# Attention with routed experts: both heads of a pair in step, each on one column half of TensorE for P V, row sums by additions on VectorE

## What was changed

Both heads of a pair go through the 12 chunks together, one score bank for each head. The two products P V of a chunk follow each other, head 0 into output partitions 0 to 63 and head 1 into 64 to 127, and run one chunk behind the scores instead of three. V loses its columns of ones: the exponentials of a column of chunks are added up on VectorE (`add`, ten times a period, both heads in one instruction), and a product with 64 columns of ones sums them over the partitions (`row_sums`, twice a period, for each head). The normalisation takes both heads at once. Projections, head norms and gate are made two periods ahead, the maxima of both heads in eight chunks' steps of the period before, with one transpose for both. The weights of V have a buffer of their own, as has the low part of Q and K. All loops are written out.

```diff
 # tables of the order
-LAG = 3
-FIRST_MAX = (1, 3)
-MAX_ROW = (9, 9)
-SUMS = (10, 3)
-VALUES = (9, 10)
-PROJECT = (9, 10)
+ADDED = [_i for _i, _s in enumerate(STC) if _s[0] > 0]
+NA = len(ADDED)
+RING = 3
+FIRST_MAX, MAX_STEP = 2, 3
+LAST_MAX = FIRST_MAX + 2 * NC // MAX_STEP - 1
...
+PERIOD = [("aug0", 1), ("aug1", 1), ("sum1", -1), ("k0", 2), ("k1", 2), ("mx", 0), ("q0", 2), ("q1", 2),
+          ("pr0", -1), ("pr1", -1), ("sum0", 0), ("nk0", 2), ("nk1", 2), ("mgu", 0), ("nq0", 2), ("nq1", 2),
+          ("gate", 2), ("mrow", 1), ("meo", 0), ("v0", 1), ("v1", 1)]
...
 # buffers
-        PRT = sb("probs", [P, 4 * CH + CAP])
-        PR = PRT[:, 0:4 * CH].rearrange("p (i w) -> p i w", w=CH)
+        PRT = sb("probs", [P, 2 * RING * CH])
+        PR = PRT[:, :].rearrange("p (i a w) -> p i a w", a=2, w=CH)
+        PS = sb("prob_sums", [P, 2, T])
-        wraw = sb("w_raw", [P, 3 * P])
+        wraw = sb("w_raw", [P, 2 * P])
+        vraw = sb("wv_raw", [P, P])
-        LO = SQ
+        LO = sb("qk_lo", [P, 2, T])
-        V = [sb(f"v{i}", [P, TB, 2, P]) for i in range(2)]
+        V = [sb(f"v{i}", [P, TB, 2, D]) for i in range(2)]
+        ones_col = sb("ones_columns", [P, D])
...
 # TensorE
-            def values_product(n, b, a, k):
-                jb, c, q0, w, _ = STC[k]
...
-                o = AV[:, q0:q0 + w]
-                pe.wait_ge(S["probs_ready"], NC * n + k + 1)
-                mm(o, V[b][:, jb, a, :], PR[:, k % 4, 0:w], start=(jb == 0), stop=(jb == 4 * c + 3)
-                   ).then_inc(S["pv_done"], 1)
+            def values_product(s, i):
+                b = s % 2
+                jb, c, q0, w, _ = STC[i]
...
+                pe.wait_ge(S["probs_ready"], 2 * NC * s + 2 * i + 2)
+                for a in range(2):
+                    last = mm(AV[D * a:D * a + D, q0:q0 + w], V[b][:, jb, a, :], probs(s, i)[:, a, :],
+                              start=(jb == 0), stop=(jb == 4 * c + 3))
+                last.then_inc(S["pv_done"], 1)
+
+            def row_sums(s, c):
+                o = spare(f"sum{c}", s)
+                pe.wait_ge(S["sums_added"], NA * s + (HALF_ADDED if c == 0 else NA))
+                for a in range(2):
+                    last = mm(o[D * a:D * a + D, :], ones_col[:, :], PS[:, a, c * CH:(c + 1) * CH], start=True, stop=True)
+                last.then_inc(S["spare_ready"], 1)
...
             def score_chunk(...):
-                wait(pe, S["probs_ready"], NC * n + i - 1)
-                o = ST[:, i % 2, 0:w]
+                wait(pe, S["probs_ready"], 2 * NC * s + 2 * i + a - 1)
+                o = ST[:, a, 0:w]
...
+            for s in range(NPAIR):
+                nxt, prep = s + 1 < NPAIR, s + 2 < NPAIR
+                for i in range(NC):
...
+                    score_chunk(s, 0, i)
+                    score_chunk(s, 1, i)
+                    maxima = nxt and FIRST_MAX <= i <= LAST_MAX
+                    g = MAX_STEP * (i - FIRST_MAX)
+                    if maxima:
+                        max_chunk(s + 1, g)
+                    if i > 0:
+                        values_product(s, i - 1)
+                    elif s > 0:
+                        values_product(s - 1, NC - 1)
+                    if maxima:
+                        max_chunk(s + 1, g + 1)
+                    if i == 0 and nxt:
+                        bias_rows(s + 1)
+                    if i == 1 and s > 0:
+                        row_sums(s - 1, 1)
+                    if i == 2 and prep:
+                        project(s + 2, 1)
+                    if i == 3:
+                        moe_step(s, i)
+                    if i == 3 and prep:
+                        project(s + 2, 0)
+                    if i == 4 and s > 0:
+                        project_out(s - 1)
+                    if i == 5:
+                        row_sums(s, 0)
+                    if i == 6 and prep:
+                        head_norm(s + 2, 1)
+                    if i == 7:
+                        moe_step(s, i)
+                    if i == 8 and prep:
+                        head_norm(s + 2, 0)
+                    if i == 9 and prep:
+                        gate(s + 2)
+                    if maxima:
+                        max_chunk(s + 1, g + 2)
+                    if i == 10 and nxt:
+                        max_row(s + 1)
+                    if i == 10:
+                        moe_step(s, i)
+                    if i >= 10 and nxt:
+                        values(s + 1, i - 10)
...
 # ScalarE
-                fn(half, AV[D:2 * D, c * CH:(c + 1) * CH], ACT.Ln).then_inc(S["sum_ln"], 1)
+                o, free = taken(f"sum{c}", s)
+                fn(half, o, ACT.Ln).then_inc(S["sum_ln"], 1)
...
+            def exponentials(s, i):
...
+                for a in range(2):
+                    act.wait_ge(S["scores"], 2 * NC * s + 2 * i + a + 1)
+                    fn(probs(s, i)[:, a, :], ST[:, a, 0:w], ACT.Exp).then_inc(S["probs_ready"], 1)
...
 # VectorE
-                v.tensor_tensor(Y[D * a:D * a + D, half], AV[0:D, half], RL[:, half], ALU.mult
-                                ).then_inc(S["y_ready"], 1)
+                v.tensor_tensor(Y[:, half], AV[:, half], RL[:, half], ALU.mult).then_inc(S["y_ready"], 1)
+            def add(s, i):
+                jb, c, q0, w, _ = STC[i]
+                done = NA * s + ADDED.index(i)
+                if jb == 1:
+                    dve.wait_ge(S["pv_done"], NC * s + i)
+                wait(dve, S["sums_added"], done)
+                dve.wait_ge(S["probs_ready"], 2 * NC * s + 2 * i + 2)
+                sums = PS[:, :, q0:q0 + w]
+                v.tensor_tensor(sums, sums, probs(s, i), ALU.add).then_inc(S["sums_added"], 1)
...
 # and on every engine, like this one of TensorE
-            period(0, 0, "FIRST", 0)
-            with pe.Fori(0, (NPAIR // 2 - 2) // 2) as it:
-                period(2 * it + 1, 1, "MID", 0)
-                period(2 * it + 2, 0, "MID", 0)
...
+            for s in range(NPAIR):
```

More of the change, by code:

```diff
@@ L78 @@
[L78 to L97, removed]
+assert NC == len(MAXC) == 12
@@ new lines, with use @@
+ORDER = [(_n, 0) for _n in PREP + ["aug0", "aug1"]] + [(_n, 1) for _n in PREP[:-1]]
+ORDER += [("mrow", 0), ("v0", 0), ("v1", 0), ("gate", 1)]
+for _s in range(NPAIR):
+    ORDER += [(_n, _s + _d) for _n, _d in PERIOD if 0 <= _s + _d < NPAIR]
+ORDER += [("sum1", NPAIR - 1), ("pr0", NPAIR - 1), ("pr1", NPAIR - 1)] + [("ft", _g) for _g in range(4)]
+PLACE = {_u: _k for _k, _u in enumerate(ORDER)}
+assert len(PLACE) == len(ORDER)
+def use(name, p):
+    k = PLACE[name, p]
+    return k % 2, k + 1, k // 2
@@ L301, in load_experts @@
[L301 to L310, removed]
+                        sp.dma_start((QX, KX)[t][b][D * t:D * t + D, a, :].bitcast(f32), LO[D * a:D * a + D, t, :]
+                                     ).then_inc(S["cross_lo_in"], 16)
@@ L327, in _ @@
             sp.dma_start(table[0:N, :].rearrange("(t p) c -> p t c", p=P), XW[:, :, :]).then_inc(S["table_out"], 16)
[L328 to L347, removed]
+            spread(0)
+            load_w(2)
+            load_wv(1)
+            for s in range(NPAIR):
+                if s + 1 < NPAIR:
+                    spread(s + 1)
+                load_experts(s)
+                load_w(s + 3)
+                load_wv(s + 2)
+                if s >= 1:
+                    sp.wait_ge(S["spare_ready"], use("pr1", s - 1)[1])
+                sp.dma_start(wp[:, :], wproj[pair(s), :, :]).then_inc(S["wp_in"], 16)
             sp.wait_ge(S["scatter_done"], 32 * NPAIR)
@@ L385, in values, with project @@
-            def values(kind, s, name, bt):
-                o = spare(kind, s, name)
+            def project(p, t):
+                pe.wait_ge(S["w_hi_ready"], p + 1)
+                pe.wait_ge(S["w_lo_ready"], p + 1)
+                for c in range(2):
+                    o = spare(f"{'qk'[t]}{c}", p)
+                    w, tokens = slice(t * P, (t + 1) * P), slice(batch(p) * T + c * CH, batch(p) * T + (c + 1) * CH)
+                    mm3(o, wh[:, w], wl[:, w], xh[:, tokens], xl[:, tokens]).then_inc(S["spare_ready"], 1)
@@ L391, in values, with head_norm @@
                 last.then_inc(S["spare_ready"], 1)
[L393 to L401, removed]
+            def head_norm(p, t):
+                pe.wait_ge(S["sq_ready"], 2 * p + 2 - t)
+                for c in range(2):
+                    o = spare(f"n{'qk'[t]}{c}", p)
+                    mm(o, blk_ones, SQ[:, t, c * CH:(c + 1) * CH], start=True, stop=True).then_inc(S["spare_ready"], 1)
@@ L454, in max_row, with bias_rows @@
-            def max_row(kind, s, name, n):
-                o = spare(kind, s, name)
-                pe.wait_ge(S["max_ready"], n + 1)
-                nc.tensor.transpose(o[0:TB, 0:P], mcol[:, :], ident).then_inc(S["spare_ready"], 1)
-            def score_chunk(n, b, a, i):
+            def bias_rows(p):
+                pe.wait_ge(S["bias_ready"], p + 1)
+                for c in range(2):
```

(218 more changed lines are left out.)

721 lines of the change are left out of this document (288 added, 433 removed).

## The computation

```python
xn = _layernorm(x)
# attention
q, k, v = xn @ Wq, xn @ Wk, xn @ Wv              # 16 heads of 64
q, k = _rmsnorm(q, q_rms_w), _rmsnorm(k, k_rms_w)
gate = softplus(einsum('bthd,hd->bht', k, u_n) / sqrt(D))
bias = -dist * omega_eff * gate                   # causal, -inf above the diagonal
attn = softmax(einsum('bihd,bjhd->bhij', q, k) / sqrt(D) + bias)
y = einsum('bhij,bjhd->bihd', attn, v) @ Wproj
# experts: top 8 of 32 by softmax, slots in order of tokens
gate, up = split(einsum('ech,efh->ecf', buf, gate_up_proj))
eo = einsum('ecf,ehf->ech', silu(gate) * up, down_proj)
return x + y + weighted_sum_of_8(eo)
```

## Baseline

| | |
|---|---|
| time, median of 3 runs | 864.63 us (864.11 to 865.73) |
| profiled execution: its time, its span | 864.14 us, 862.3 us |
| PE, PEld busy | 798.2 us (93%), 536.8 us (62%) |
| DVE, ACT, POOL busy | 493.3 us (57%), 476.4 us (55%), 167.9 us (19%) |
| granted TensorE clock, mean | 0.955 |
| instructions | 14188 |

### Profiler output for the unedited kernel

One profiled execution on the slowest core, in us unless ns is written; L12 is line 12 of the kernel. 1 busy time (PEld: TensorE's weight loads), 2 busy tenths in 40 slices (PEclk: granted clock), 3 DMA queues, 4 the chain that ended last, 5 costly groups with the idle time before them and its releaser, 6 DMA issues.

```text
span 862.3 us, 14188 instructions
## 1 busy us (share of the span) xinstructions
PE 798.2 (93%) x3666; PEld 536.8 (62%) x3666; DVE 493.3 (57%) x1266; ACT 476.4 (55%) x910; POOL 167.9 (19%) x123
## 2 busy tenths in 40 slices
PE   2728899999999999999999999999999999999995
PEld 2526576666657576676667666676657666676763
DVE  6776555655556555656555565755565565555632
ACT  2402656566564756566564656556565756656451
POOL 1021212122222212122221302122221211222201
PEclk9956999999999999999999999999999999999998
DMA  4181341517153242616143251616234151615204
GB/s 139 53 189 31 85 75 54 126 37 150 40 115 64 69 92 56 129 37 149 39 102 78 47 115 37 149 37 141 47 83 80 50 124 39 149 37 125 49 8 103
DMA packets 39903, 71.82 MB, mean 83 GB/s; under 512 B 6507, under 2 KB 25835, under 8 KB 39820
## 3 DMA queue, kind: packets, MB, share of 16 engines
q1 hardware_dynamic: 33164, 66.19, 33.7%
q0 software_dynamic: 6144, 4.72, 3.8%
q10 hardware_dynamic: 512, 0.13, 0.1%
HBM read 14.37 MB, written 5.65 MB: 23 GB/s over the span
## 4 chain that ended last, share of the span: by engine, by line
PE 81%; DVE 9%; issue 4%; ACT 2%; DMA 2%; ACTq 1%; DVEq 0%; SPq 0%
PE AV L567 26%; PE SM L450 10%; PE ST L465 8%; PE ST L466 7%; PE XB L397 6%; PE XB L403 4%; PE XB L368 4%; PE XB L370 3%; PE XB L369 3%; PE XB L503 3%; PE XB L410 2%; PE ST L468 2%; PE XB L485 2%; ACT qk_sq L665 1%; DVE gate_work L825 1%
## 5 line engine op out<-in xcount | busy, mean ns | idle before, releaser
L567 PE MATMUL AV<-probs,v 128*128 128x512 f32 (+3 forms) x768 | 328.5, 510 | 0.0
L776 ACT ACTIVATE probs<-ST 128x512 f32<-128x512 f32 (+3 forms) x384 | 186.2, 487 | 231.3 <-PE ST L468 162.0
L450 PE MATMUL SM<-KM,QM 96*128 96x512 f32 (+3 forms) x384 | 187.4, 494 | 9.5 <-DVE row_max L908 4.8
L465 PE MATMUL ST<-cross 128*128 128x512 f32 (+3 forms) x384 | 189.0, 492 | 0.2 <-ACT probs L776 0.2
L908 DVE CUSTOM_DVE_ANT_0 causal_scores<-SM,causal_of_max 128x128 bf16<-128x128 f32 (+3 forms) x256 | 124.5, 489 | 76.6 <-PE SM L450 74.8
L567 PEld LDWEIGHTS AV<-probs,v 128*128 128x128 f32 x768 | 133.6, 197 | 11.3 <-issue 0.5
L466 PE MATMUL ST<-QM,KM 97*128 97x512 f32 (+3 forms) x384 | 135.2, 352 | 0.0
L911 DVE TENSOR_REDUCE row_max_halves<-SM 128x1 f32<-128x512 f32 x128 | 88.5, 691 | 59.9 <-PE SM L450 52.3
L1144 POOL TENSOR_TENSOR qk_sq<-qk,qk_hi 128x1024 f32<-128x1024 f32 x32 | 75.3, 2352 | 238.6 <-DVE qk_hi L863 238.6
L1167 POOL DMA_INDIRECT residual_and_experts<-expert_rows,slot_token_pair x32 | 51.4, 1608 | 343.1 <-DVE expert_rows L949 304.1
L450 PEld LDWEIGHTS SM<-KM,QM 96*128 96x128 f32 x384 | 74.1, 194 | 49.8 <-DVE row_max L908 13.5
(11 more groups left out here) (129 smaller groups left out, 1030.3 us busy)
## 6 DMA issues: line engine op xcount, KB each, us to landing
cross<-qk_hi SPq DMA_DIRECT2D x64, 256.0 KB, 5.2
cross<-qk_sq SPq DMA_DIRECT2D x64, 256.0 KB, 6.7
KM<-qk_hi SPq DMA_DIRECT2D x32, 256.0 KB, 3.7
QM<-qk_hi SPq DMA_DIRECT2D x32, 256.0 KB, 3.8
w_raw<-in_w SPq DMA_DIRECT2D x17, 192.0 KB, 2.6
w_gate_up<-in_gup SPq DMA_DIRECT2D x16, 192.0 KB
w_down<-in_dwn SPq DMA_DIRECT2D x16, 96.0 KB
token_table<-attn_out_T SPq DMA_DIRECT2D x1, 1280.0 KB, 6.0
```

What stands on the lines that cost most here:

```text
L450: last = mm(o, QM[b][0:MROW, a, ib * P:(ib + 1) * P], KM[b][0:MROW, a, j0:j0 + w], start=True, stop=True)
L465: mm(o, KX[b][:, a, keys], QX[b][:, a, q0:q0 + w], start=True, stop=False)
L567: mm(o, V[b][:, jb, a, :], PR[:, k % 4, 0:w], start=(jb == 0), stop=(jb == 4 * c + 3)).then_inc(S["pv_done"], 1)
L776: fn(PR[:, i % 4, 0:w], ST[:, i % 2, 0:w], ACT.Exp).then_inc(S["probs_ready"], 1)
```

## A guess before measuring

The prediction took TensorE to bound the periods. Its terms, -3.2 + 2.6 + 0.8 + 1.3 - 3.0, gave -1.5 us a period, -24 us, plus 9 us of prologue: 849 us, range 800 to 902; faster 0.53, slower 0.42.

## Measured

The edit cost 14.2% of the run time.

| | before | after |
|---|---|---|
| time, median of 4 runs | 865.18 us (864.11 to 866.46) | 989.59 us (983.03 to 991.41) |
| span of the profiled execution | 862.3 us | 988.4 us |
| mean granted TensorE clock | 0.955 | 0.826 |
| first score product starts at | 76.8 us | 95.0 us |

The changed kernel is slower, by a ratio of 1.142 (95% interval 1.137 to 1.148), 124 us.

A forecast was written before the change was run, and what follows sets the result against it.

The forecast's parts named there:

- VectorE's new work: Ten additions a period, less the halved `y` products, take VectorE from 57% to about 73% busy: +1.3 us of stalls.
- P V 14.0 to 10.8 us a period: In TensorE's P V products, only the middle two of four records overlap, three record times for four: -3.2 us a period.
- Changes between halves and whole array: On TensorE, about 28 switches a period between half and whole array, put at +0.8 us a period.
- Row sums: Four new 512-column products a period on TensorE: 3.4 us alone, +2.6 us with the same overlap as P V.
- earlier preparation, one transpose of maxima, no loops: Preparation two periods ahead and the rest give back much of the non-PE chain, at most 4 us a period: -3.0 us.
- Longer prologue: The longer start before the periods adds 9 us to the whole kernel.
- no overlap: f32 products on the two halves don't overlap: P V stays 14.0 us, sums cost 3.4 us, kernel about 905 us.
- full overlap: Head 0 and head 1 overlap fully: P V falls to 7 us, the sums to 1.7 us, kernel about 800 us.

## Looking back

### Why the prediction was wrong

The prediction was 849 us, faster; the kernel took 990 us. It priced VectorE's new work at 1.3 us of stalls a period, from busy shares, and the main cause of the loss is one that this step had no term for: **VectorE's new additions of two SBUF operands stand still while GpSimd subtracts.** The changed kernel issues the addition of a chunk right behind the copy that releases GpSimd's subtraction of the low part. An addition of 128x1024 then takes 3.39 us instead of 1.22. With GpSimd's subtraction cut from 1024 to 16 columns the changed kernel took 864.1 instead of 989.6 us; with the subtraction moved to VectorE and nothing left out, 907.8 us. The cut is worth 125 us, or 7.8 us for each of 16 periods. The same cut in the kernel before gave 14 us; there it is a gate operation of 16 columns that was held (0.55 us in the median instead of 0.18). The Trainium skill states this in the page "SBUF — State Buffer", section "SBUF: two separate sides": VectorE operations with two SBUF inputs and GpSimd operations reading SBUF need the same pair of ports, which one of them locks for its whole instruction. The traces agree, by the 3.39 us, and by the 0.69 us of an addition with one PSUM operand, which was not held.

Point by point, and what the steps of the prediction were worth:

- *P V 14.0 to 10.8 us a period, as only two of four records overlap.* Wrong in the mechanism: the trace has all four weight loads within 0.1 us and the matmuls starting in pairs 0.5 us apart, 1.01 us for two heads at 512 columns in halves against 1.72 us on the whole array. P V fell to 14% of 988 us, 8.6 us a period, at a partly lower clock.
- *Changes between halves and whole array +0.8 us a period.* Put down without a source, and much too small: 0.15 us on the way in and 0.19 us on the product behind, 0.34 us for each of some 13 groups, is 4.4 us a period. That left 0.52 of 0.86 us at 512 columns. The Trainium skill, page "TensorEngine Tiling (Array Packing)", section "Key Properties", has it that a change of tiling mode drains the engine, without a figure; the 0.15 and 0.19 us agree. The two errors cancelled, by luck: with subtraction and additions both cut, P V in halves was 49 us faster than on the whole array (840.0 and 888.7 us, one run each), 3.1 us for each of 16 periods, against 3.2 - 0.8 = 2.4 us forecast.
- *Row sums +2.6 us a period.* Right in size: each of the two groups takes about 1.0 us and 0.2 us on the product behind, 2.4 us in all (the change into and out of halves, counted above too, is in it).
- *VectorE's new work costs 1.3 us of stalls a period.* This step failed: the additions' collision with GpSimd cost 7.8 us a period on top. It was right in size only where GpSimd was out of the way: cutting the additions as well took 864.1 to 840.0 us (a single run), 1.5 us a period. What failed was to take VectorE's load from busy shares alone, without asking what runs on GpSimd beside it.
- *-3.0 us a period from earlier preparation, one transpose of maxima, no loops.* Too much. With subtraction and additions cut and P V on the whole array, the new order has a period of 49.7 us; the old order with the subtraction cut has 47.9 us. The new one holds the 2.4 us of row sums, so order and loops gave some 0.6 us (an estimate). This compares two kernels that differ in more than the order.
- *Longer prologue +9 us.* It was 18.2 us: the first score product starts at 95.0 instead of 76.8 us, as all 24 maxima of the first pair and the second pair's projections now come first.

The two other outcomes that the prediction named don't follow from its own terms. With no overlap they add up to 3.4 + 0.8 + 1.3 - 3.0 = 2.5 us a period, some 914 us and not 905; with full overlap to -7.0 + 1.7 + 0.8 + 1.3 - 3.0 = -6.2 us, some 775 us and not 800. Overlap was full, and still the kernel was far from either.

With GpSimd's subtraction cut in both kernels, the change is still slower, 864.1 against 849.4 us: 48.6 against 47.9 us a period, and the longer prologue, of which the end gives some back (from the last set of bias transposes at 782.6 us, near the start of the last period but one, to the end at 865.6 us it is 41.5 us for each of the two, which hold no preparation). So the collision turned a small loss into a large one, and the forecast gain wasn't there without it either: by the periods, halves gave 2.9 us, row sums cost 2.4, VectorE's load 1.8, and the order gave the remaining 0.6, which makes +0.7 us where -1.5 was forecast.

### What to carry to other kernels

Before giving VectorE an operation with two SBUF inputs, look at what GpSimd does in that place of the period: here such an operation, started behind GpSimd's subtraction of two SBUF operands, waited until that ended, however small it was (2.34 us instead of 0.17 at 16 columns), while one with a PSUM operand did not. It isn't so for all that GpSimd does: beside its indirect DMA from 557.17 to 558.76 us the 16-column gate operation L857 of the changed kernel, all in SBUF, took its usual 0.17 us. Count column halves with the change into and out of them (0.34 us here, a gain at 512 columns and a loss at 128). Where TensorE is the bottleneck, price a few microseconds of standing still with the lower clock that may follow.
